# The block diagonal of the second interaction layer written by DMA from ScalarE's queue, and its softmax sums taken over four field blocks

## The chip, the cores and the metric

The kernel runs on one core of a Trainium2 chip. The metric is the device time of one execution in microseconds (us). TensorE, VectorE, ScalarE and GpSimd compute; SyncE only begins transfers. All data are float32.

## The reference

A batch of B = 512 rows picks F = 40 embeddings of K = 32 numbers each from forty tables. Two interaction layers (200 outputs each) and a small MLP follow. Cut to what matters:

```python
res = inputs                               # B, 40, 32
for wq, wk, wv, cw in params:              # two layers
    phi = einsum('bfk,bgk->bkfg', inputs * wk, res * wq)
    alpha = softmax(phi, axis=2)           # over the 40 fields f
    x = alpha * transpose(inputs * wv, (0, 2, 1))[:, :, :, None]
    out = einsum('bkc,cj->bjk', x.reshape(B, K, -1), cw[0])
    outs.append(out); res = out            # g: 40 in layer 0, 200 in layer 1
z = concatenate(outs, axis=1).sum(axis=-1) # sum over k
y = relu(relu(concat([z, dense]) @ W1 + b1) @ W2 + b2) @ W3
```

In layer 1, for each row b and each k, an outer product of 40 by 200 numbers goes through an exponential, is summed over the 40 fields, divided by that sum, weighted and contracted.

## The kernel before, in words

A tile is GROUPS = 4 rows of the batch by 32 values of k, so 128 partitions; there are TILES = 128 tiles. Every engine runs the same loop over steps n from -9 to 138 in its own order, and semaphores tie them. In step n the kernel does layer 1 of tile n (arguments, exponentials, sums), the normalisation and pooling of tile n-1, the transposition and staging of tile n-2, and layer 0 of tiles n+2 to n+4. Octets are eight tiles that share prepared operands (`ways`, `best0`, `wd`).

Layer 1 of a tile: for each of NI = 5 field blocks i, `args1(n, i)` (L710 to L725) writes the outer products of 8 fields by 200 into the PSUM tile `wide` with eight matmuls. Each multiplies a 32-row block of `xr` with a block of `diag`: for each k, 8 field values stand on a diagonal and all else is zero. `wide` has one buffer, so block i+1 waits until ScalarE's `exp1(n, i)` (L554 to L558) has read block i into `e1`. `sums(n, i)` (L727 to L737) adds block i into `sum_ps` with eight matmuls. VectorE takes the reciprocal (L507); SyncE writes it to memory (`inverse`, L285) and reads it back spread over the partitions in four transfers (`inv_bc`, L289); ScalarE's `spread` (L560 to L565) copies each part into `bank_i`; VectorE's `normalise` (L454) multiplies `e1`, and TensorE's `pool1` (L746) and `pool1_late` (L754) contract it in the next step.

The order in ScalarE's step, before: copy of `x0t` (L584), copy of `pooled` (L588), `exp1(n,0)`, `spread(n-1,0)`, copy of z at one step in eight, `exp1(n,1)`, `spread(n-1,1)`, copy of `res` (L606), two copies into `stage` (L613, L616), `exp1(n,2)`, `spread(n-1,2)`, `exp1(n,3)`, `spread(n-1,3)`, `exp1(n,4)`, `xr` (L640), layer 0's exponential (L644). The order in TensorE's step: `turn0` (L697), `pool1(n-2,3)`, `pool1_late(n-2)`, `args1(n,0)`, half of `res0` (L706), `args1(n,1)`, the other half, `turn_pooled` (L763), `args1(n,2)`, `sums(n,0)`, `pool1(n-1,0)`, `args1(n,3)`, `sums(n,1)`, `pool1(n-1,1)`, `args1(n,4)`, `pool1(n-1,2)`, `sums(n,2)`, `sums(n,3)`, `sums(n,4)`. Pieces of z (L783) stand between them. `sum_ps` and `res_ps` share one PSUM bank, `bank_r`.

GpSimd builds `vsel` (L369), the arguments of layer 0 (L379, L383), its weighting (L390), `r1` (L410), and, last in a step, `diag` for the next tile (`spread_diag`, L354 to L360), by a multiplication of `wd` with a mask over all 128 by 1280 elements. `diag` has one buffer, so this waits for the last `args1` of tile n. `xr` has two buffers, `res` nine.

ScalarE begins no transfer in this kernel. All plain transfers are on SyncE's queue, the table gathers on GpSimd's.

Of the kernel before, what the change touches and what calls it, by code (L numbers as in the profile page):

```python
# [2 lines left out]
P = 128  # L3
# [7 lines left out]
KH = K // 2  # L11
# [11 lines left out]
RING = 9  # L23
# [14 lines left out]
IDENT, SEL, MASK_K, MASK_F, SIGN, SELZ, FOLD, CONSTS = 0, 128, 192, 208, 216, 220, 280, 312  # L38
# [42 lines left out]

def build(nc, dram, out):
# [10 lines left out]
    with ExitStack() as ctx:  # L93
# [12 lines left out]
        mask_k = consts[:, MASK_K:MASK_K + KH]  # L106
# [17 lines left out]
        best0_neg = sb("best0_neg", [P, OCT, F])  # L124
# [18 lines left out]
        z_acc = sb("z_acc", [P, 2, G1])  # L143
        zt = sb("zt", [HG + DENSE, 4, B])
# [3 lines left out]
        warm = sb("warm", [P, 1])  # L148
# [8 lines left out]
        def piece_of(flat, j):  # L157
# [8 lines left out]
                      piece_of(diag[:, :, :, :, :].rearrange("p h i k f -> p (h i k f)"), 0)]  # L166
        spare_homes = [piece_of(spare[:, 6 * B:], j) for j in range(6)]
# [55 lines left out]
        diag_ready = sem("diag_ready")  # L223
        args1_done = sem("args1_done")
        exp1_ready = sem("exp1_ready")
        sum1_done = sem("sum1_done")
# [108 lines left out]
        def _(pool):  # L335
# [18 lines left out]
            def spread_diag(m):  # L354
                pool.wait_ge(wd_ready, m // OCT + 1)
                need(pool, args1_done, NI * m)
                pool.tensor_tensor(  # L357
                    diag[:, :, :, :, :].rearrange("p h i k f -> p (h i) k f"),
                    wd[m // OCT % 2][:, m % OCT, :, :].rearrange("p h (i f) -> p (h i) f", f=FB).unsqueeze(2).to_broadcast([P, 2 * NI, KH, FB]),
                    mask_k.unsqueeze(1).unsqueeze(3).to_broadcast([P, 2 * NI, KH, FB]), ALU.mult).then_inc(diag_ready, 1)  # L360

# [32 lines left out]
            def step(n):  # L394
# [4 lines left out]
                if n == -1:  # L399
                    spread_diag(0)  # L400
# [38 lines left out]
                if tile(n + 1) and n >= 0:  # L439
                    spread_diag(n + 1)  # L440
# [5 lines left out]
        def _(dve):  # L446
            dve.memset(cw0[PAIRS0 % P:P, TCHUNKS - 1, :], 0.0).then_inc(pads_cleared, 1)
# [16 lines left out]
            def prepare(n):  # L464
# [13 lines left out]
                o = octet_at(n, 6)  # L478
                if o is not None:
                    w = ways[o % 2]  # L480
                    dve.scalar_tensor_tensor(out=best0_neg[:, :, :], in0=w[:, R, :, :], scalar=0.0,
                                             in1=ends[:, 1, :].unsqueeze(2).to_broadcast([P, OCT, F]),
                                             op0=ALU.is_lt, op1=ALU.mult).then_inc(best_parts, 1)
# [53 lines left out]
        def _(act):  # L537
            act.wait_ge(loads_in, LOADS)
            act.activation(warm[:, :], sign, ACT.Exp)
# [20 lines left out]
            def spread(m, b):  # L560
# [4 lines left out]
                act.copy(inv_ps, inv_bc[:, b, :]).then_inc(spread1, 1)  # L565

# [8 lines left out]
            def step(n):  # L575
# [18 lines left out]
                if prev:  # L594
                    spread(n - 1, 0)
                if k is not None:
# [5 lines left out]
                if tile(n + 2):  # L602
                    m = n + 2
                    act.wait_ge(res_done, m + 1)
                    need(act, z0_done, (m - RING + OCT // 2) // OCT + 1 if m >= RING else 0)
                    act.copy(res[:, m % RING, :], res_ps).then_inc(res_copied, 1)  # L606
# [13 lines left out]
                if here:  # L620
                    exp1(n, 2)
                if prev:
# [13 lines left out]
                if tile(n + 1):  # L636
                    m = n + 1
                    act.wait_ge(r1_spread, 2 * (m + 1))
                    need(act, args1_done, NI * (m - 1))
                    act.activation(xr[m % 2][:, :, :], r1_dup[:, :, :], ACT.Relu, scale=sign).then_inc(xr_ready, 1)  # L640
# [7 lines left out]
            def copy_z(k):  # L648
                if z0_tiles(k):
                    act.wait_ge(z0_done, k + 1)  # L650
                    act.copy(z_acc[:, 0, :], z_view[:, 0, 0:G1]).then_inc(z_copied, 1)
                if k >= 2:
                    act.wait_ge(z1_done, PIECES * (k - 1))
# [28 lines left out]
        def _(pe):  # L682
# [27 lines left out]
            def args1(n, i):  # L710
                if i == 0:
                    pe.wait_ge(xr_ready, n + 1)
                    pe.wait_ge(diag_ready, n + 1)
# [5 lines left out]
                for h in range(2):  # L719
                    for b in range(GROUPS):  # L720
                        at_b = slice(b * K, (b + 1) * K)
                        last = pe.matmul(wide[:, b, h * G1:(h + 1) * G1],  # L722
                                         diag[at_b, h, i, :, :].rearrange("p k f -> p (k f)"),
                                         xr[n % 2][at_b, h, :], start=True, stop=True)
                last.then_inc(args1_done, 1)  # L725

            def sums(m, i):  # L727
                pe.wait_ge(exp1_ready, NI * m + i + 1)
                if i == 0:
                    pe.wait_ge(res_copied, min(m + 3, TILES))  # L730
                for h in range(2):
                    for b in range(GROUPS):
                        last = pe.matmul(sum_ps[b * K:(b + 1) * K, :], sel_w[:, h, :],  # L733
                                         e1[m % 2][:, b, i, h * G1:(h + 1) * G1],
                                         start=i == 0 and h == 0, stop=i == NI - 1 and h == 1)
# [61 lines left out]
            def z0_sum(k):  # L797
                now = z0_tiles(k)
                if not now:
                    return  # L800
                need(pe, z_kept, z_kept_before(k))
                pe.wait_ge(res_copied, now[-1][0] + 1)
                seen = set()
                for m, t in now:
                    j = t % GROUPS
# [168 lines left out]
```

## Time and profile before

| | us |
|---|---|
| median of 3 runs | 2715.19 |
| lowest, highest | 2708.16, 2716.65 |
| the profiled execution's own time | 2714.87 |
| its span, first to last instruction | 2713.1 |
| TensorE busy | 2576.8 (95%) |
| VectorE busy | 2012.0 (74%) |
| GpSimd busy | 1920.8 (71%) |
| ScalarE busy | 1830.4 (67%) |

Busy time counts compute instructions; instructions that begin a transfer are not in it and appear in views of their own, as SPq, ACTq or POOLq with an op DMA_DIRECT2D. TensorE's rows are in two parts: PE for matmuls, PEld for weight loads that overlap them. One float32 matmul of the program is two instructions in the trace. The granted clock of TensorE over the span was 0.992 of full speed.

### The profile page before, as it was taken

What the parts mean: (1) busy time and instruction counts of PE and PEld (TensorE: products, weight loads), DVE (VectorE), ACT (ScalarE), POOL (GpSimd) and SP (SyncE); (2) the same over time, 40 slices, a digit from 0 to 9 for tenths busy, and PEclk for the clock granted to TensorE, in tenths of its full rate; (3) what the DMA queues carried; (4) which work ended last, traced back from release to release, by engine and by line L of the source; (5) the groups of instructions that cost most, each with busy time, mean ns of one, the idle gap of its engine ahead of it and who ended that gap; (6) DMA issues with size and microseconds to landing.
All of it is one profiled execution on the core that took longest, in us unless ns stands there. A gap on an engine that the chain in (4) does not pass through costs nothing.

```text
span 2713.1 us, 87131 instructions
## 1 busy us (share of the span) xinstructions
PE 2576.8 (95%) x39316; PEld 1964.6 (72%) x39316; DVE 2012.0 (74%) x1714; ACT 1830.4 (67%) x2141; POOL 1920.8 (71%) x984
## 2 busy tenths in 40 slices
PE   0699999999999999999999999999999999999988
PEld 0577777777777777777777777777777777777765
DVE  0487878777777877878777787877877787787752
ACT  0377777777767777777767767677676777767652
POOL 7878778676778878766768888776776767766620
PEclk9899999999999999999999999999999999999998
DMA  1012233332333333323233333232322323223242
GB/s 36 19 55 58 64 87 92 91 94 81 89 91 88 96 87 88 95 87 93 86 86 90 89 99 88 80 97 87 93 85 82 93 82 102 86 86 104 85 133 96
DMA packets 136287, 231.77 MB, mean 85 GB/s; under 512 B 16635, under 2 KB 103483, under 8 KB 135916
## 3 DMA queue, kind: packets, MB, share of 16 engines
q1 hardware_dynamic: 130796, 223.56, 27.8%
q8 instruction: 310, 5.08, 0.8%
q0 software_dynamic: 5120, 2.63, 0.7%
q14 instruction: 61, 0.50, 0.1%
HBM read 213.02 MB, written 13.11 MB: 83 GB/s over the span
## 4 chain that ended last, share of the span: by engine, by line
PE 82%; DMA 5%; ACT 5%; DVE 3%; POOL 3%; issue 1%; ACTq 0%; POOLq 0%
PE wide L722 19%; PE bank_r L706 19%; PE bank_r L733 16%; PE bank_q L746 12%; PE wide L697 6%; PE bank_z L783 4%; ACT e L558 4%; DMA inverse<-inv 3%; DMA inv_bc<-inverse 3%; PE bank_q L754 2%; DVE e L454 2%; PE bank_q L763 2%; POOL rows L343 1%; DVE inv L507 1%; ACT x0t L584 1%
## 5 line engine op out<-in xcount | busy, mean ns | idle before, releaser
L454 DVE TENSOR_TENSOR e<-e,bank_i 128x2000 f32<-128x2000 f32 x512 | 1145.5, 2237 | 421.9 <-ACT bank_i L565 421.2
L558 ACT ACTIVATE e<-wide 128x1600 f32<-128x1600 f32 x640 | 964.6, 1507 | 293.0 <-PE wide L722 289.4
L722 PE MATMUL wide<-xr,diag 32*128 32x200 f32 x10240 | 616.5, 354 | 36.3 <-ACT e L558 17.7
L706 PE MATMUL bank_r<-cw,x0t 128*128 128x200 f32 x3328 | 636.6, 343 | 3.3 <-ACT x0t L584 3.3
L706 PEld LDWEIGHTS bank_r<-cw,x0t 128*128 128x128 f32 x3328 | 558.2, 191 | 64.4 <-issue 60.3
L722 PEld LDWEIGHTS wide<-xr,diag 32*128 32x128 f32 x10240 | 421.7, 185 | 222.7 <-issue 114.0
L733 PE MATMUL bank_r<-e,consts 128*32 128x200 f32 x10240 | 511.2, 335 | 6.0 <-ACT res L606 5.4
L565 ACT COPY bank_i<-inv_bc 128x400 f32<-128x400 f32 x512 | 254.5, 497 | 333.6 <-DMA inv_bc<-inverse 177.5
L357 POOL TENSOR_TENSOR diag<-wd,consts 128x1280 f32<-128x1280 f32 x128 | 307.2, 2400 | 223.6 <-PE wide L722 223.1
L390 POOL TENSOR_TENSOR x_pad<-x_pad,ways 128x1600 f32<-128x1600 f32 x128 | 462.5, 3613 | 1.5 <-DVE x_pad L515 1.5
L746 PE MATMUL bank_q<-e,vsel 128*32 128x200 f32 x8192 | 448.5, 337 | 2.4 <-ACT stage L616 2.4
L369 POOL TENSOR_TENSOR vsel<-vt,mask_w 128x320 f32<-128x320 f32 x128 | 103.6, 810 | 444.4 <-PE bank_q L754 444.4
L733 PEld LDWEIGHTS bank_r<-e,consts 128*32 128x32 f32 x10240 | 309.1, 110 | 148.3 <-issue 68.8
L383 POOL TENSOR_TENSOR x_pad<-x_pad,ways 128x1600 f32<-128x1600 f32 x128 | 374.0, 2922 | 10.0
L379 POOL TENSOR_TENSOR x_pad<-ways,best 128x1600 f32<-128x1600 f32 x128 | 369.3, 2885 | 7.7 <-PE wide L697 4.2
L746 PEld LDWEIGHTS bank_q<-e,vsel 128*32 128x32 f32 x8192 | 240.8, 110 | 114.2 <-issue 55.4
L507 DVE RECIPROCAL inv<-bank_r 128x200 f32<-128x200 f32 x128 | 180.2, 1408 | 148.3 <-PE bank_r L733 148.3
L584 ACT COPY x0t<-wide 128x1664 f32<-128x1664 f32 x128 | 198.0, 1547 | 128.5 <-PE wide L697 128.5
L511 DVE TENSOR_REDUCE sum<-x_pad 128x40 f32<-128x1600 f32 x128 | 225.7, 1763 | 30.9 <-ACT x_pad L644 30.9
L515 DVE TENSOR_TENSOR x_pad<-x_pad,bank_i 128x1600 f32<-128x1600 f32 x128 | 233.1, 1821 | 4.5
L697 PE MATMUL wide<-consts,x_pad 128*128 128x128 f32 x1664 | 211.2, 278 | 25.6 <-POOL x_pad L390 21.6
L697 PEld LDWEIGHTS wide<-consts,x_pad 128*128 128x128 f32 x1664 | 180.8, 142 | 65.9 <-issue 57.6
(77 smaller groups left out, 1769.4 us busy)
## 6 DMA issues: line engine op xcount, KB each, us to landing
inv_bc<-inverse SPq DMA_DIRECT2D x512, 200.0 KB, 3.2
cw<-in_cw SPq DMA_DIRECT2D x303, 312.5 KB
inverse<-inv SPq DMA_DIRECT2D x128, 100.0 KB
rows<-in_tbl,ids_sb POOLq DMA_INDIRECT x160, 2.5
e<-in_cw SPq DMA_DIRECT2D x6, 312.5 KB
x_pad<-in_cw SPq DMA_DIRECT2D x4, 312.5 KB
cw<-in_cw SPq DMA_DIRECT2D x1, 1200.0 KB
cw<-in_w SPq DMA_DIRECT2D x1, 800.0 KB
```

What stands on the lines that cost most here:

```text
L357: pool.tensor_tensor(diag[:, :, :, :, :].rearrange("p h i k f -> p (h i) k f"), wd[m // OCT % 2][:, m % OCT, :, :].rearrange("p h (i f) -> ...
L379: pool.tensor_tensor(x0[m % 2], w[:, A, m % OCT, :].unsqueeze(1).to_broadcast([P, F, F]), best0[m // OCT % 2][:, m % OCT, :].unsqueeze(2). ...
L383: pool.tensor_tensor(x0[m % 2], x0[m % 2], w[:, R, m % OCT, :].unsqueeze(2).to_broadcast([P, F, F]), ALU.mult).then_inc(args0_ready, 1)
L390: pool.tensor_tensor(x0[m % 2], x0[m % 2], ways[m // OCT % 2][:, V, m % OCT, :].unsqueeze(1).to_broadcast([P, F, F]), ALU.mult).then_inc(w ...
L454: dve.tensor_tensor(part, part, inv_ps.unsqueeze(1).to_broadcast([P, NI, 2 * G1]), ALU.mult).then_inc(norm1_ready, 1)
L558: act.activation(e1[n % 2][:, :, i, :], wide[:, :, 0:2 * G1], ACT.Exp).then_inc(exp1_ready, 1)
L565: act.copy(inv_ps, inv_bc[:, b, :]).then_inc(spread1, 1)
L697: last = pe.transpose(wide_x0t[:, c * P:(c + 1) * P], x0_pad[m % 2][:, c * P:(c + 1) * P], ident)
L706: last = pe.matmul(res_ps, x0t[:, c, :], cw0[:, c, :], start=c == 0, stop=c == TCHUNKS - 1)
L722: last = pe.matmul(wide[:, b, h * G1:(h + 1) * G1], diag[at_b, h, i, :, :].rearrange("p k f -> p (k f)"), xr[n % 2][at_b, h, :], start=Tru ...
L733: last = pe.matmul(sum_ps[b * K:(b + 1) * K, :], sel_w[:, h, :], e1[m % 2][:, b, i, h * G1:(h + 1) * G1], start=i == 0 and h == 0, stop=i ...
L746: last = pe.matmul(pooled_view[j * K:(j + 1) * K, 0, 0:G1], vsel[:, b, 2 * j + h, :], e1[m % 2][:, b, j, h * G1:(h + 1) * G1], start=b == ...
```

## The change

`diag` gets two buffers of [128, 10, 16, 8], which VectorE clears once at the start. From then on only the diagonal is written: ScalarE begins sixteen transfers a tile, one for each k modulo 16, each over 8 partitions and with ten pieces of 8 floats on each of them. They stand in ScalarE's step between `spread(n-1,0)` and `exp1(n,1)`. GpSimd's `spread_diag` goes; in its place it adds block 0 and block 1 of `e1` into `e1_two`, between L383's and L390's work. TensorE's `sums` go over blocks 2, 3, the added pair and 4. `res0` is in three parts (6, 5 and 2 of its 13 chunks), the last behind `args1(n,2)` where `sums(n,0)` stood; the copy of `res` moves behind `exp1(n,2)`. To make room, `xr` has one buffer, `res` five, `best0_neg` lies in `z_acc` (with waits for that), and the layer-0 part of z is summed every four tiles instead of every eight.

```diff
-RING = 9
+RING = 5
@@ build
-        xr = [sb(f"xr{i}", [P, 2, G1]) for i in range(2)]
-        diag = sb("diag", [P, 2, NI, KH, FB])
+        xr = sb("xr", [P, 2, G1])
+        diag = [sb(f"diag{i}", [P, 2 * NI, KH, FB]) for i in range(2)]
+        e1_two = sb("e1_two", [P, GROUPS, 2 * G1])
@@ gpsimd
-            def spread_diag(m):
-                pool.wait_ge(wd_ready, m // OCT + 1)
-                need(pool, args1_done, NI * m)
-                pool.tensor_tensor(diag ... wd ... mask_k ..., ALU.mult).then_inc(diag_ready, 1)
...
                     below0_times_r(n + 4)
+                    if tile(n):
+                        pool.wait_ge(exp1_ready, NI * n + 2)
+                        need(pool, two_summed, n)
+                        pool.tensor_tensor(e1_two[:, :, :], e1[n % 2][:, :, 0, :], e1[n % 2][:, :, 1, :], ALU.add).then_inc(two_ready, 1)
                     weigh0(n + 3)
...
-                if tile(n + 1) and n >= 0:
-                    spread_diag(n + 1)
@@ vector
+            for i in range(2):
+                dve.memset(diag[i][:, :, :, :], 0.0).then_inc(diag_cleared, 1)
...
-                    need(dve, diag_ready, OCT * (o - 1))
+                    for i in range(2):
+                        need(dve, diag_in[i], 16 * KH * OCT * (o - 1) // 2)
@@ scalar
+            def spread_diag(m):
+                act.wait_ge(wd_ready, m // OCT + 1)
+                need(act, args1_done, NI * (m - 1))
+                for k in range(KH):
+                    act.dma_start(diag[m % 2][k::KH, :, k, :],
+                                 wd[m // OCT % 2][k::KH, m % OCT, :, :].rearrange("p h (i f) -> p (h i) f", f=FB)).then_inc(diag_in[m % 2], 16)
...
                 if prev:
                     spread(n - 1, 0)
+                if n == -1:
+                    act.wait_ge(diag_cleared, 2)
+                    spread_diag(0)
+                if tile(n + 1):
+                    if n >= 0:
+                        spread_diag(n + 1)
...
-                if tile(n + 2):
-                    m = n + 2
-                    act.wait_ge(res_done, m + 1)
-                    act.copy(res[:, m % RING, :], res_ps).then_inc(res_copied, 1)
...
                 if here:
                     exp1(n, 2)
+                if tile(n + 2):
+                    m = n + 2
+                    act.wait_ge(res_done, m + 1)
+                    need(act, z0_done, (m - RING + GROUPS) // GROUPS if m >= RING else 0)
+                    act.copy(res[:, m % RING, :], res_ps).then_inc(res_copied, 1)
@@ tensor
             def args1(n, i):
                 if i == 0:
                     pe.wait_ge(xr_ready, n + 1)
-                    pe.wait_ge(diag_ready, n + 1)
+                    pe.wait_ge(diag_in[n % 2], 16 * KH * (n // 2 + 1))
...
             def sums(m, i):
-                pe.wait_ge(exp1_ready, NI * m + i + 1)
-                if i == 0:
+                if i == 1:
+                    pe.wait_ge(two_ready, m + 1)
+                else:
+                    pe.wait_ge(exp1_ready, NI * m + i + 1)
+                if i == 2:
                     pe.wait_ge(res_copied, min(m + 3, TILES))
...
-                    res0(n + 2, TCHUNKS // 2, TCHUNKS)
+                    res0(n + 2, 6, 11)
...
                     args1(n, 2)
-                    sums(n, 0)
+                if tile(n + 2):
+                    res0(n + 2, 11, TCHUNKS)
...
                     args1(n, 3)
-                    sums(n, 1)
+                    sums(n, 2)
...
-                    sums(n, 2)
                     sums(n, 3)
+                    sums(n, 1)
                     sums(n, 4)
```

## Rows read from the trace of the kernel before

**Rows 1.** The page, busy time of each engine over the span.
```profile
PE 2576.8 (95%) x39316; PEld 1964.6 (72%) x39316; DVE 2012.0 (74%) x1714; ACT 1830.4 (67%) x2141; POOL 1920.8 (71%) x984
```

**Rows 2.** Windows: PE, PEld, DVE, ACT, POOL busy us (instructions), clock, DMA share, GB/s.
```profile
1000.00:1500.00 500.00, 497.11 (x7706) 379.62 (x7702) 394.77 (x336) 358.30 (x417) 369.73 (x186) 1.00 0.31 89
```

**Rows 3.** Groups of instructions, 500 to 2500 us: busy, mean ns | idle before.
```profile
L357 POOL TENSOR_TENSOR diag<-wd,consts 128x1280 f32<-128x1280 f32 x101 | 242.3, 2399 | 169.9 <-PE wide L722 169.6
...
L733 PE MATMUL bank_r<-e,consts 128*32 128x200 f32 x8012 | 398.9, 335 | 4.3 <-ACT res L606 3.8
...
L706 PE MATMUL bank_r<-cw,x0t 128*128 128x200 f32 x2612 | 495.6, 341 | 0.0
...
L379 POOL TENSOR_TENSOR x_pad<-ways,best 128x1600 f32<-128x1600 f32 x101 | 291.6, 2887 | 0.0
...
L390 POOL TENSOR_TENSOR x_pad<-x_pad,ways 128x1600 f32<-128x1600 f32 x100 | 361.3, 3613 | 0.0
```

**Rows 4.** Waits, 500 to 2500 us: total us, times, longest.
```profile
PE wide L722 <- ACT e L558: 1.4, 3, 0.8
...
ACT e L558 <- PE wide L722: 220.0, 353, 1.2
ACT bank_i L565 <- DMA inv_bc<-inverse: 128.7, 97, 3.4
```

**Rows 5.** Chain that ended last, in order of time: start us, us, what.
```profile
1295.56 2.07 PE bank_r L733 x48
...
1299.10 2.53 DMA inverse<-inv
...
1301.64 3.32 DMA inv_bc<-inverse
...
1305.04 0.51 ACT bank_i L565
```

**Rows 6.** Timeline of one step: start us, us, engine, instructions.
```profile
1301.00 0.96 PE L722 MATMUL wide<-xr,diag 32*128 32x200 f32 x16
...
1301.89 2.30 PE L706 MATMUL bank_r<-cw,x0t 128*128 128x200 f32 x12
...
1305.47 1.50 ACT L558 ACTIVATE e<-wide 128x1600 f32<-128x1600 f32 x1
...
1308.01 0.96 PE L722 MATMUL wide<-xr,diag 32*128 32x200 f32 x16
...
1314.91 2.21 PE L733 MATMUL bank_r<-e,consts 128*32 128x200 f32 x48
...
1320.58 0.96 PE L722 MATMUL wide<-xr,diag 32*128 32x200 f32 x16
```

**Rows 7.** SyncE's transfer instructions at the start: start us, us.
```profile
1.79 0.42 SPq L265 DMA_DIRECT2D field_w<-in_field_w  x1
2.26 0.42 SPq L266 DMA_DIRECT2D field_d<-in_field_d  x1
...
7.44 0.42 SPq L268 DMA_DIRECT2D field_t<-in_field_t  x1
```

**Rows 8.** SyncE's lines with transfers: ns of one min/median/max.
```profile
L285 SPq DMA_DIRECT2D inverse<-inv x128: 617/625/705, 126.3 to 2660.2; - x128
...
L280 SPq DMA_DIRECT2D cw<-in_cw x300: 282/289/697, 131.4 to 2675.0; - x150
...
L330 SPq DMA_DIRECT2D out<-inv_bc x1: 242/242/242, 2711.5 to 2711.5; - x1
```

**Rows 9.** Landing time in the view of the tile inv_bc.
```profile
DMA to landing us min/median/max: 3.0/3.2/3.8
```

**Rows 10.** Timeline of TensorE, 100 to 113 us, before the loop is full.
```profile
107.16 1.72 PE L722 MATMUL wide<-xr,diag 32*128 32x200 f32 x16 [4.83 <-ACT x0t L584]
108.81 4.00 PE L706 MATMUL bank_r<-cw,x0t 128*128 128x200 f32 x12
```

**Rows 11.** Windows around it, the same columns as before.
```profile
100.00:110.00 10.00, 5.17 (x39) 4.46 (x38) 4.32 (x7) 4.89 (x5) 9.92 (x5) 0.77 0.00 0
```

More of the change, by code:

```diff
@@ L79, in z0_tiles, with z0_half @@
     return [(m, m - (OCT * k - OCT // 2)) for m in range(OCT * k - OCT // 2, OCT * k + OCT // 2) if tile(m)]
+def z0_half(n):
+    q, r = divmod(n + 2, GROUPS)
+    return q if r == 0 and 1 <= q <= TILES // GROUPS else None
 def build(nc, dram, out):
@@ L143, in build @@
         z_acc = sb("z_acc", [P, 2, G1])
+        best0_neg = z_acc[:, :, :].rearrange("p r g -> p (r g)")[:, 0:OCT * F].rearrange("p (t f) -> p t f", f=F)
         zt = sb("zt", [HG + DENSE, 4, B])
@@ L165, in build @@
         late_homes = [piece_of(vt[:, :, :].rearrange("p i q -> p (i q)"), 0),
-                      piece_of(diag[:, :, :, :, :].rearrange("p h i k f -> p (h i k f)"), 0)]
-        spare_homes = [piece_of(spare[:, 6 * B:], j) for j in range(6)]
+                      piece_of(diag[0][:, :, :, :].rearrange("p i k f -> p (i k f)"), 0),
+                      piece_of(diag[1][:, :, :, :].rearrange("p i k f -> p (i k f)"), 0)]
+        spare_homes = [piece_of(spare[:, 6 * B:], j) for j in range(5)]
         last_homes = early_homes + first_layer_homes + late_homes + spare_homes
@@ L222, in build @@
         xr_ready = sem("xr_ready")
-        diag_ready = sem("diag_ready")
+        diag_cleared = sem("diag_cleared")
+        diag_in = [sem(f"diag_in{i}") for i in range(2)]
         args1_done = sem("args1_done")
         exp1_ready = sem("exp1_ready")
+        two_ready = sem("two_ready")
+        two_summed = sem("two_summed")
         sum1_done = sem("sum1_done")
@@ L732, in sums @@
                     for b in range(GROUPS):
-                        last = pe.matmul(sum_ps[b * K:(b + 1) * K, :], sel_w[:, h, :],
-                                         e1[m % 2][:, b, i, h * G1:(h + 1) * G1],
-                                         start=i == 0 and h == 0, stop=i == NI - 1 and h == 1)
+                        part = e1_two[:, b, :] if i == 1 else e1[m % 2][:, b, i, :]
+                        last = pe.matmul(sum_ps[b * K:(b + 1) * K, :], sel_w[:, h, :], part[:, h * G1:(h + 1) * G1],
+                                         start=i == 2 and h == 0, stop=i == NI - 1 and h == 1)
+                if i == 1:
+                    last.then_inc(two_summed, 1)
                 if i == NI - 1:
@@ L795, in selz_w, with z0_sum @@
                 return consts[:, at_t:at_t + OCT_ROWS]
[L797 to L800, printed above, removed]
+            def z0_sum(q):
+                k, half = divmod(q, 2)
                 need(pe, z_kept, z_kept_before(k))
[L802 to L805, printed above, removed]
-                    last = pe.matmul(z_view[j * K:(j + 1) * K, 0, 0:G1], selz_w(t), res[:, m % RING, :],
-                                     start=j not in seen, stop=t >= GROUPS or (m + GROUPS, t + GROUPS) not in now,
+                pe.wait_ge(res_copied, GROUPS * q)
+                for j in range(GROUPS):
+                    m = GROUPS * (q - 1) + j
+                    last = pe.matmul(z_view[j * K:(j + 1) * K, 0, 0:G1], selz_w(GROUPS * half + j), res[:, m % RING, :],
+                                     start=q <= 2, stop=half == 1 or q == TILES // GROUPS,
                                      skip_group_check=True)
-                    seen.add(j)
                 last.then_inc(z0_done, 1)
@@ L870, in step @@
                 if tile(n + 2):
-                    res0(n + 2, 0, TCHUNKS // 2)
+                    res0(n + 2, 0, 6)
                 if here:
```

34 lines of the change are left out of this document (13 added, 21 removed).

## The prediction

> **What bounds the kernel now.** I read the busy times first. Over the whole span TensorE is busy 95% and nothing else is over 75% [rows 1]. In the middle it is tighter: 497.1 of 500 us [rows 2]. GpSimd's `diag` instruction ran 101 times in 2000 us [rows 3], so a step takes 2000 / 101 = 19.8 us, and TensorE has work for nearly all of it. The waits agree: it waited for an exponential 3 times in 2000 us, 1.4 us in all, while ScalarE waited 220.0 us for TensorE's arguments and 128.7 us for the landing of `inv_bc` [rows 4]. TensorE is the bound, ScalarE its servant with idle time.
>
> How much room does that leave? There is a second loop, the one through the sums, and I measure it from the timeline, because the change puts something into it:
> - from the start of `args1(n,2)`, at 1308.01, to the end of the last sums, 1314.91 + 2.21 = 1317.12: 9.11 us [rows 6];
> - from the end of the sums, 1295.56 + 2.07 = 1297.63, over reciprocal, write of `inverse` (2.53) and read of `inv_bc` (3.32), to the start of `spread(n-1,0)` at 1305.04: 7.41 us [rows 5];
> - from there to the start of `exp1(n,1)` at 1305.47: 0.43 us [rows 5, 6];
> - that exponential, 1.50, and 0.04 to hand over (the usual gap to the next matmul): 1.54 us [rows 6].
>
> Together 18.49 us, against a step of 19.8. In the timeline `exp1(n,1)` ends at 1306.97 and `args1(n,2)` starts at 1308.01 [rows 6]: the same 1 us of room, seen directly. Whatever is put between `spread(n-1,0)` and `exp1(n,1)` is free for about 1 us and costs the whole kernel after that.
>
> **The change part by part.**
>
> *The sums.* 8012 instructions took 398.9 us, 0.0498 each [rows 3]. Sixteen fewer a tile take 0.80 us from TensorE's step: 19.8 to 19.0. If TensorE stays the bound that is 0.80 x 128 = 102 us. In the loop through the sums it is nearly nothing: eight matmuls go (-0.80), but two chunks of `res0`, four instructions at 495.6 / 2612 = 0.19 [rows 3], come behind `args1(n,2)` (+0.76). The loop is 18.45 us without the transfers.
>
> *GpSimd.* `diag` (2.40) goes; the addition of 128x1600 elements is nearest to L379 of the same form, 2.89, with L390's 3.61 as its upper end [rows 3]: +0.5 to +1.2 us in a step in which GpSimd is busy 369.73 / 500 x 19.8 = 14.6 us [rows 2]. It is needed only for the last but one group of sums, and by its place behind about 7 us of other work it is done some 10 us into the step, of 19. Cost 0; that work hides it. It delays L390 by 2.9 us, whose result is wanted at the next step's start, and the wait for the last `args1`, which held `diag` back (169.9 us idle [rows 3]), is gone.
>
> *Moved and rearranged.* The copy of `res` comes later, but is used a step later through `r1` and `xr`. `xr` with one buffer waits for the last `args1`, which `exp1(n,4)` ahead of it on ScalarE has waited for already. The ring of five, the sums for z every four tiles, `best0_neg` in `z_acc`: their waits ask for work of an earlier step. The clears run while VectorE waits for its first loads. All together 0, at worst 0.2 us a step either way.
>
> *The sixteen transfers.* ScalarE begins none in the trace, so the price of beginning one comes from SyncE. With no waits between them, SyncE's transfer instructions at the start took 0.42 us and began 0.47 apart (1.79, 2.26), and so they went on up to 7.44: no queue pushed back, but none was cheap either [rows 7]. Others: 0.29 for `cw`, one run a partition over 100 partitions; 0.62 for `inverse`, which like the new ones reads SBUF with its side cut in several dimensions; 0.24 for the single row of the output [rows 8]. The new ones have few partitions, which speaks for less, and three dimensions on one side, which speaks for more. I take the start's 0.42 and its gap of 0.04: 16 x 0.465 = 7.4 us a step. The ends are 16 x (0.29 + 0.04) = 5.3 and 16 x (0.62 + 0.05) = 10.7 us; from below, even the cheapest one in the trace would make 16 x 0.28 = 4.5.
>
> These come on ScalarE in order, and an instruction that begins a transfer keeps those behind it from being started. Queued behind are the copy for z, `exp1(n,1)`, `spread(n-1,1)` and the rest. TensorE waits for `exp1(n,1)` before `args1(n,2)` and VectorE for `spread(n-1,1)`. The idle time of ScalarE (5.7 us of a step) does not take them up: it lies in other places, most of it before the exponentials, which wait for TensorE. So the loop becomes 18.45 + 7.4 = 25.85 us, which is over TensorE's 19.0. What is late next is all of it: VectorE and GpSimd get the same 6 us of slack.
>
> The Trainium skill, "DMA: Bandwidth & Descriptors", section "Issuing engines are not separate DMA queues", says that beginning transfers on several engines saves only sequencer time, which is usually small relative to the DMA itself. By that rule the sixteen would be nearly free and the sum would be that of the first rival; SyncE's rows do not show it as small here, 0.42 us beside a landing of 3.2 us, sixteen times over [rows 7, 9]. In "Why a DMA increments its semaphore by 16 and not by 1" the same page gives 512 sequencer cycles for one such instruction on generations before the one it describes; with the 1.2 GHz that "Advanced Engine Details and Errata", Clock Domains, states for the sequencers of both SP and ACT, that is an estimate of 0.43 us each and 6.8 us for sixteen, and the step would be 25.3 us.
>
> *The data of the transfers.* 1280 runs of 32 bytes a tile, 41 KB. They are asked for a whole step before their use and landing takes 3.2 us [rows 9], so they are hidden; DMA engines are busy 31% [rows 2].
>
> *The clock.* With a step of 25.85 us TensorE does 19.0 us of work, so it stands idle for about 6.8 us in one piece, ahead of `args1(n,2)`. In the filling of the loop, after an idle 4.83 us, eight argument matmuls took 1.72 instead of 0.96 and twelve `res0` instructions 4.00 instead of 2.30 [rows 6, 10], that is, at about the lower level (1.2 GHz) although the granted clock's record averages 0.77 there [rows 11]. If that happens in every step it is 0.76 + 1.70 = 2.5 us, part of it under waits. Ends 0 and 2.5; I take 0.85.
>
> **The sum.** A step of 25.85 + 0.85 = 26.7 us against 19.8: +6.9, times 127 steps that have the transfers = 876 us. The profiled execution took 2714.87 us beside its span of 2713.1, 0.3 below the median of the runs; so 2715 + 876 = 3591, say 3590 us. With the ends: 5.3 without clock loss gives 23.75, +3.95, 3217 us; 10.7 with 2.5 gives 31.65, +11.85, 4220 us.
>
> **The rivals.**
> 1. *Beginning a transfer is cheap on ScalarE* (about 0.05 us, or done beside its compute). Then the loop is 18.45 + 0.8 = 19.25 or less, within a quarter microsecond of TensorE's 19.0, and the kernel is faster: 2715 - 102 = 2613, or 2645 at 19.25. It is the case on the other side. It decides below 0.08 us each: 18.45 + D = 19.8 at D = 1.35, 0.084 a transfer. For it: no row shows ScalarE's price, and it has 5.7 us idle. Against it: not one of SyncE's is under 0.24. 14%.
> 2. *In between*: part of the price overlaps the work already given to ScalarE, or one costs 0.1 to 0.25. D of 1.3 to 4 gives 19.75 to 22.45, 2709 to 3052 us. For it: compute already started can run on beside the first ones, which is at most `spread`'s 0.5 us. 8%, of which 2% within 0.3% of before.
> 3. *The clock falls in every step, and more than once*: besides 2.5 us, the arguments and sums in the loop at the lower level. With D = 7.4 and half of the 9.1 us between `args1(n,2)` and the last sums doubled, 25.85 + 4.5 = 30.4 us, 4060 us. For it: 25% idle where today there is under 1%. The skill's "TensorE: Matmul & The Clock Gate", What's actually happening, says that activity releases the throttle and that idle time brings it back; this rival is where that rule bites each step. 12%.
> 4. My forecast, 5.3 us of issue with no clock loss to 10.7 with 0.85 (18.45 + 10.7 + 0.85 = 30.0), 3217 to 4010: 66%.
>
> So faster 0.14, within 0.3% 0.02, slower 0.84 (0.3%, 8 us, is about what a measurement here tells from no change). The likeliest case's own range is 3217 to 4010; the one that should hold 8 in 10 goes down into rival 2 and up into rival 3: 2950 to 4080.
>
> **What would show it.** On ScalarE's queue, sixteen DMA_DIRECT2D a step, 0.3 to 0.65 us each, standing between `spread` and `exp1`; TensorE's busy share near 75%, with one idle piece of 6 to 7 us before `args1(n,2)`, released by ScalarE's exponential; 16 fewer instructions a tile on the line of the sums; `res0` in 12, 10 and 4; the addition on GpSimd at 2.9 us without anybody waiting for it; and stretches of lower granted clock. The prediction is wrong if the sixteen take under 1.3 us together (then TensorE stays the bound at 19.0), or if `exp1(n,1)` starts right behind `spread(n-1,0)` while they are being begun, or if TensorE's wait is for `diag` itself.

## The result and the profile after

The changed kernel takes 4122.18 us (median of 4 runs, 4113.38 to 4130.21) against 2713.05 us (4 runs): 1.519 times as long, 95% interval 1.517 to 1.521. That is slower, as forecast, and by the mechanism forecast, with two of its terms priced too low: the time is 42 us above the stated range and 530 us above the predicted 3590. The profiled execution spans 4117.5 us.

The page of the changed kernel, busy time of each engine, answers to [rows 1]; the windows line answers to [rows 2].

```profile
PE 2811.7 (68%) x37268; PEld 2072.8 (50%) x37268; DVE 2042.0 (50%) x1716; ACT 1822.6 (44%) x2141; POOL 2069.1 (50%) x984
```
```profile
1500.00:2500.00 1000.00, 699.68 (x9348) 517.05 (x9348) 515.22 (x435) 455.39 (x534) 523.40 (x247) 0.83 0.22 60
```

ScalarE computes almost exactly as long as before (1822.6 against 1830.4 us), and its share fell from 67% to 44%. Hardly any work was added, and every engine waits more. GpSimd's busy time rose by 148 us, since its addition takes longer than the multiplication that it replaces. TensorE's rose by 235 us although it has 2048 instructions fewer, and its granted clock in the middle of the run is 0.83 where it was 1.00.

Who waits for whom, 500 to 3500 us (97 steps), answers to [rows 4]:

```profile
POOL e_two L407 <- ACT e L563: 905.2, 97, 11.4
PE wide L741 <- ACT e L563: 904.2, 97, 11.5
ACT e L563 <- issue: 834.9, 85, 10.4
ACT e L563 <- PE wide L741: 449.1, 385, 2.9
...
ACT bank_i L570 <- DMA inv_bc<-inverse: 122.2, 94, 3.5
```

TensorE now waits 9.3 us in every step for one exponential. That exponential waited for "issue", which means that the page names no releaser. The timeline shows what stood there (start us, us, engine, what), and answers to [rows 6]:

```profile
2010.37 1.71 PE L741 MATMUL wide<-xr,diag 32*128 32x200 f32 x16 [9.13 <-ACT e L563]
...
2012.01 1.70 PE L725 MATMUL bank_r<-cw,x0t 128*128 128x200 f32 x4
...
2013.64 1.56 PE L770 MATMUL bank_q<-e,vsel 128*32 128x200 f32 x16
...
2021.51 0.86 PE L756 MATMUL bank_r<-e,consts 128*32 128x200 f32 x16
...
2029.65 0.50 ACT L570 COPY bank_i<-inv_bc 128x400 f32<-128x400 f32 x1 [1.08 <-DMA inv_bc<-inverse]
2029.73 10.21 ACTq L576 DMA_DIRECT2D diag<-wd  x16
...
2039.99 1.50 ACT L563 ACTIVATE e<-wide 128x1600 f32<-128x1600 f32 x1 [9.84 <-issue]
```

Sixteen transfers take 10.21 us to begin, and `exp1(n,1)` starts 0.05 us after the last. The loop of the prediction can be read off here: `args1(n,2)` 2010.37 to the end of the sums 2022.37 is 12.00 us; to the start of `spread`, 7.28; to the start of the exponential, 10.34; to the next `args1(n,2)`, at 2041.55, 1.56. Together 31.18 us. A single step misleads in one point: TensorE has eight or sixteen instructions for z in the first stretch, depending on the step. So here are the means of all steps between 400 and 2560 us, read from the timelines in the same way, with the run e5_clock_held from below beside them (us):

| stretch | before | changed | e5_clock_held |
|---|---|---|---|
| `args1(n,2)` to the end of the sums | 9.34 | 11.75 | 9.35 |
| to the start of `spread` | 7.36 | 7.38 | 7.29 |
| to the start of `exp1(n,1)` | 0.56 | 10.40 | 10.53 |
| to the next `args1(n,2)` | 2.67 | 1.56 | 6.32 |

In a view of the tile `diag`, one transfer (ns, min/median/max):

```profile
L576 ACTq DMA_DIRECT2D diag<-wd x206: 609/611/627, 1999.8 to 2380.4; - x103
```

### The profile page after: what moved, and what is told of

Same layout as the page of the kernel before. It is cut to its first block, busy times and chain, and to the rows that moved or that the text cites. A ratio compares the mean times of both kernels' runs of the same rounds, so it can differ in the third digit from the quotient of the medians.

```text
span 4117.5 us, 85250 instructions
## 1 busy us (share of the span) xinstructions
PE 2811.7 (68%) x37268; PEld 2072.8 (50%) x37268; DVE 2042.0 (50%) x1716; ACT 1822.6 (44%) x2141; POOL 2069.1 (50%) x984
## 3 DMA queue, kind: packets, MB, share of 16 engines
q10 hardware_dynamic: 180224, 5.31, 2.3%
## 4 chain that ended last, share of the span: by engine, by line
PE 37%; ACTq 30%; DMA 17%; ACT 6%; DVE 4%; issue 3%; POOL 2%; POOLq 0%
ACTq L576 30%; PE wide L741 11%; DMA inv_bc<-inverse 9%; PE bank_q L770 9%; PE bank_r L756 9%; DMA inverse<-inv 8%; ACT e L563 5%; PE bank_r L725 5%; DVE inv L512 4%; PE bank_z L807 2%; POOL rows L351 1%; PE bank_z L838 0%; PE wide L845 0%; POOL x_pad L383 0%; POOL x_pad L379 0%
## 5 line engine op out<-in xcount | busy, mean ns | idle before, releaser
L741 PE MATMUL wide<-xr,diag 32*128 32x200 f32 x10240 | 726.8, 405 | 1213.5 <-ACT e L563 1199.0
L741 PEld LDWEIGHTS wide<-xr,diag 32*128 32x128 f32 x10240 | 501.1, 216 | 1431.8 <-ACT e L563 1276.2
L407 POOL TENSOR_TENSOR e_two<-e 128x1600 f32<-128x1600 f32 x128 | 458.5, 3582 | 1219.5 <-ACT e L563 1219.5
L725 PE MATMUL bank_r<-cw,x0t 128*128 128x200 f32 x3328 | 764.4, 380 | 3.3 <-ACT x0t L596 3.3
L725 PEld LDWEIGHTS bank_r<-cw,x0t 128*128 128x128 f32 x3328 | 618.7, 211 | 122.7 <-issue 118.8
L770 PE MATMUL bank_q<-e,vsel 128*32 128x200 f32 x8192 | 525.7, 382 | 2.6 <-ACT stage L629 2.3
L390 POOL TENSOR_TENSOR x_pad<-x_pad,ways 128x1600 f32<-128x1600 f32 x128 | 462.1, 3610 | 3.3 <-DVE x_pad L520 3.3
L383 POOL TENSOR_TENSOR x_pad<-x_pad,ways 128x1600 f32<-128x1600 f32 x128 | 372.1, 2907 | 10.0
L756 PE MATMUL bank_r<-e,consts 128*32 128x200 f32 x6144 | 334.3, 335 | 0.1
L756 PEld LDWEIGHTS bank_r<-e,consts 128*32 128x32 f32 x6144 | 186.7, 110 | 84.3 <-issue 33.2
L716 PE MATMUL wide<-consts,x_pad 128*128 128x128 f32 x1664 | 211.1, 278 | 24.1 <-POOL x_pad L390 20.2
```

What stands on the lines that cost most here:

```text
L383: pool.tensor_tensor(x0[m % 2], x0[m % 2], w[:, R, m % OCT, :].unsqueeze(2).to_broadcast([P, F, F]), ALU.mult).then_inc(args0_ready, 1)
L390: pool.tensor_tensor(x0[m % 2], x0[m % 2], ways[m // OCT % 2][:, V, m % OCT, :].unsqueeze(1).to_broadcast([P, F, F]), ALU.mult).then_inc(w ...
L407: pool.tensor_tensor(e1_two[:, :, :], e1[n % 2][:, :, 0, :], e1[n % 2][:, :, 1, :], ALU.add).then_inc(two_ready, 1)
L716: last = pe.transpose(wide_x0t[:, c * P:(c + 1) * P], x0_pad[m % 2][:, c * P:(c + 1) * P], ident)
L725: last = pe.matmul(res_ps, x0t[:, c, :], cw0[:, c, :], start=c == 0, stop=c == TCHUNKS - 1)
L741: last = pe.matmul(wide[:, b, h * G1:(h + 1) * G1], diag[n % 2][at_b, h * NI + i, :, :].rearrange("p k f -> p (k f)"), xr[at_b, h, :], sta ...
```

## The experiments

Steps below are the mean distance of `xr` instructions between 400 and 2560 us: 19.94 us in the kernel before, 31.07 in the changed one. The edits are against the changed kernel unless they say otherwise.

**e1_sync: SyncE begins the sixteen.**

```diff
@@ sync
             for n in range(1, TILES + 1):
                 spread_inverse(n - 1)
+                if tile(n + 1):
+                    spread_diag(n + 1)      # the same sixteen, sp.dma_start
...
@@ scalar
...
-                        spread_diag(n + 1)
```

> The changed kernel with the same sixteen transfers a tile begun by SyncE, right behind the four reads of inv_bc, instead of by ScalarE. Theory (the loss is ScalarE's queue held for 10.2 us a step): ScalarE is free again, TensorE is the bound at 19.0 us a step, 2610 to 2650 us. Rival (the transfers themselves or the diagonal's late landing cost): the time stays above 3500 us. Second rival: SyncE becomes late with the pieces of cw1, which now stand behind 10.2 us of other transfers: 2680 to 2900 us, with TensorE waiting on the line of z.

Measured 2789.2 us, ratio 1.025 [1.022, 1.029]. 1333 us of the loss go when ScalarE no longer begins the transfers, though the same transfers move the same bytes. So it is not their data or landing: the first rival falls. But no gain either. TensorE waited for ScalarE's exponential and copies, and for pieces of cw1 (the weights for z) only 3.4 us. Waits, 500 to 2500 us:

```profile
PE wide L747 <- ACT e L575: 60.9, 70, 3.0
PE bank_q L776 <- ACT stage L635: 22.3, 12, 2.0
...
PE bank_z L813 <- DMA cw<-in_cw: 3.4, 3, 1.7
...
SPq L297 <- DMA inverse<-inv: 290.3, 98, 5.5
```

SyncE's wait for the write of `inverse` to land is 3.0 us in the mean (290.3 / 98), where it was 2.1 in the kernel before; the write is now begun right behind the sixteen and the pieces of cw1. The second rival had the right queue and the right range, but the wrong victim.

**e2_gpsimd_diag: the change without its transfers.** GpSimd's old `spread_diag` in one buffer, at the end of its step, beside the addition.

```diff
+                if tile(n + 1) and n >= 0:
+                    spread_diag(n + 1)      # pool.tensor_tensor, as before
...
@@ scalar
...
-                        spread_diag(n + 1)
```

> The changed kernel without the transfers: GpSimd makes the diagonal by its multiplication at the end of its step, as before, in one buffer, and also adds the two field blocks. So only the sums over four groups, the moved res0 and res and the small rings are left of the change. Theory (the rest of the change is worth its 0.8 us a step): TensorE bound, 2610 to 2650 us. Rival (GpSimd, at 14.6 + 3.6 = 18.2 us a step plus its waits, becomes the bound): 2700 to 2850 us, with TensorE waiting for diag or x_pad.

Measured 2730.9 us, ratio 1.006 [1.004, 1.008], in the rival's range. So the rest of the change, which I had priced at -0.8 us a step, brings nothing in this company. Waits, 500 to 2500 us:

```profile
PE bank_q L775 <- ACT stage L634: 24.4, 12, 2.1
PE wide L746 <- POOL diag L367: 20.1, 26, 2.6
```

Two things took the gain. GpSimd, now busy 91% of this stretch, is late with `diag` in one step of four. And once in eight tiles a step takes 22.5 us in the mean, where it takes 20.2 in the kernel before: the second instruction for `best0` moved into the step of the first one's sum, so VectorE reaches the normalisation later, `spread(n-1,1)` waits for it, and behind that on ScalarE stand the copy into `stage` and `exp1(n,2)`. Its price is in both this kernel and e1_sync, whose same step takes 22.5 us in the mean.

**e3_eight: half the transfers.**

```diff
-                for k in range(KH):
+                for k in range(8):
...
```

> The changed kernel with only eight of the sixteen transfers (half of the diagonal stays zero). Theory (a straight price of 0.638 us each on ScalarE's queue, on a loop of 18.15 us, and a loss of 2.5 us a step by the lower clock that needs the long idle piece): 18.15 + 5.1 = 23.25 us a step without clock loss, 3150 us, up to 25.75 and 3470 us with it. Rival (a fixed cost of the transfers, not their number): near 4100 us.

Measured 3444 us (one run). Timeline of e3_eight:

```profile
2006.18 5.09 ACTq L576 DMA_DIRECT2D diag<-wd  x8
...
2013.40 1.72 PE L741 MATMUL wide<-xr,diag 32*128 32x200 f32 x16 [4.61 <-ACT e L563]
```

Steps of 25.76 us: from 16 to 8 transfers the step falls by 5.3 us for 5.1 us of issue. The straight price stands, and so does most of the clock loss (23.25 would be the step without it): behind an idle piece of 4.3 us in the mean, `args1(n,2)` still ran at the lower level in 68 of 82 steps.

**e4_one_run: a simpler target.**

```diff
-                    act.dma_start(diag[m % 2][k::KH, :, k, :],
-                                 wd[...][k::KH, m % OCT, :, :].rearrange("p h (i f) -> p (h i) f", f=FB))
+                    act.dma_start(diag[m % 2][k::KH, :, :, :].rearrange("p i k f -> p (i k f)")[:, 0:2 * F],
+                                 wd[...][k::KH, m % OCT, :, :].rearrange("p h f -> p (h f)"))
```

> The changed kernel with its sixteen transfers to a contiguous place of each partition: one run of 320 bytes a partition instead of ten of 32 (the diagonal is not made). Theory (the price of beginning one follows the dimensions of its two sides, 0.42 us as SyncE's simple ones): D = 16 x 0.465 = 7.4 instead of 10.2, 3700 to 3800 us. Rival (the price is one of ScalarE's queue or of the few partitions, whatever the form): 0.61 us each, 4120 us.

Measured 4099 us (one run). One transfer takes 0.581 us instead of 0.611. The ten pieces a partition cost 0.03 us; the theory that a simple form would cost 0.42 falls. The half microsecond saved in each step does not show in the step, which stays at 31.04 us: the stretch from `args1(n,2)` to the end of the sums takes 12.2 us instead of 11.75, for a reason that was not looked into.

**e6_forms: the price by itself.** Eighteen transfers at the start of the kernel before, on ScalarE's queue and then on SyncE's.

```diff
+            for at in (0, 80):
+                act.dma_start(flat[0::16, at:at+80], consts[0::16, 0:80]).then_inc(forms_act, 16)
...
+            for at in (...):
+                act.dma_start(flat[0:32, at:at+80], dram['cw0'][0:32, 0:80]).then_inc(forms_act, 16)
```

> The kernel before with eighteen more transfers at its very start on ScalarE's queue and then the same on SyncE's, two each of nine forms (into e1 before it is used): 8 partitions in steps of 16 with one run or ten, 8 next to each other, 1, 16 and 128 partitions from SBUF; 8, 32 and 100 partitions from memory. Theory A (the price is that of ScalarE's queue): ScalarE's are all near 0.58 to 0.61 us and SyncE's of the same form 0.3 to 0.45. Theory B (the price is that of the form): both queues pay the same for the same form, and 8 partitions out of SBUF cost 0.58 on both. Theory C: an SBUF source costs more than a memory source, whatever the partitions.

Two of each form, ns min/median/max, in one run of 2715.9 us. Ten runs on 8 partitions out of SBUF, 1 partition and 128 partitions out of SBUF, 100 partitions and 32 partitions from memory; ScalarE (ACTq) and SyncE (SPq):

```profile
L567 ACTq DMA_DIRECT2D e<-consts x2: 622/626/631, 17.3 to 18.0; - x2
...
L571 ACTq DMA_DIRECT2D e<-consts x2: 578/592/606, 20.1 to 20.7; - x2
...
L575 ACTq DMA_DIRECT2D e<-consts x2: 612/617/622, 22.6 to 23.2; - x2
...
L579 ACTq DMA_DIRECT2D e<-in_cw x2: 315/339/363, 25.0 to 25.3; - x2
...
L581 ACTq DMA_DIRECT2D e<-in_cw x2: 351/392/432, 25.7 to 26.1; - x2
...
L285 SPq DMA_DIRECT2D e<-consts x2: 597/614/631, 32.8 to 33.5; - x2
...
L289 SPq DMA_DIRECT2D e<-consts x2: 575/581/587, 35.6 to 36.2; - x2
...
L299 SPq DMA_DIRECT2D e<-in_cw x2: 326/374/422, 41.0 to 41.3; - x2
```

Theory C holds for these forms, and so does the half of theory B that says that both queues pay the same; theory A falls. From SBUF into SBUF a transfer takes 0.58 to 0.73 us to begin (the very first one of the series 1.16), for 1 partition as for 128, on either queue; from memory into SBUF, with plain sides, 0.29 to 0.49, and one 0.73. The row of before that was nearest was the write of `inverse`, an SBUF source, with 0.625 [rows 8]; I had taken the start's loads from memory with 0.42 [rows 7]. The source alone does not sort every row of the kernel before. The store of the output, one row out of SBUF into memory, took 0.24 [rows 8]; the read of `inv_bc`, from memory with a repeating source, 0.6; and three small loads from memory at the start 0.58, 0.68 and 0.71. What makes these cheap or dear was not tried.

**e5_clock_held and e9_clock_held_32: TensorE kept busy in its idle piece.** The extra matmuls write into the bank in which `res0` is accumulating, and these two kernels do not compute the reference's numbers; that the one comes from the other is likely and not shown.

```diff
+                if here and n < TILES - 2:
+                    for _ in range(64):        # 32 in e9
+                        pe.matmul(bank_r[:, G1:256], ident, ident[:, 0:256 - G1], start=True, stop=True)
                 if here:
                     args1(n, 2)
```

> The changed kernel with 64 matmuls more in each step, on columns of bank_r that nothing uses, ahead of args1(n,2): they fill TensorE's idle piece of 9.1 us and compute nothing that is used. Theory (the sixteen transfers cost 28.5 us a step by their place and the lower clock behind the idle piece the other 2.5 of 31.0): the args1(n,2), res0 and pool1 behind it take 0.96, 0.94 and 0.88 us instead of 1.71, 1.70 and 1.56, the step is 28.5 us and the run 3800 us. Rival (the clock costs nothing on the path): 4100 us or more.

Measured 4432 us (one run), far above the theory. It lies in the rival's range, but for a reason of its own: the 64 matmuls took 14.4 us and ran 5.3 us past the exponential. The part behind them is clean (timeline of e5_clock_held):

```profile
2001.29 0.96 PE L741 MATMUL wide<-xr,diag 32*128 32x200 f32 x16
2002.18 0.94 PE L725 MATMUL bank_r<-cw,x0t 128*128 128x200 f32 x4
...
2003.06 0.89 PE L770 MATMUL bank_q<-e,vsel 128*32 128x200 f32 x16
...
2009.55 0.86 PE L756 MATMUL bank_r<-e,consts 128*32 128x200 f32 x16
```

The same instructions that took 1.71, 1.70 and 1.56 us behind the idle piece take 0.96, 0.94 and 0.89. From `args1(n,2)` to the end of the sums it is 9.12 us here, a step with eight instructions for z, and 9.35 in the mean of all steps, where the changed kernel has 11.75 and the prediction had 9.07 without clock loss. So the lower level (1.2 GHz) behind the idle piece costs 2.4 us a step on the path. TensorE's busy time agrees: counted from the start of one matmul to that of the next, idle time left out, it is 21.7 us a step in the changed kernel and 19.25 in e12_split below, which has the same instructions at the full clock.

> e5_clock_held with 32 matmuls in place of 64, 7.2 us of the idle piece of 9.1 (64 took 14.4 us and stood in the way for 5.3 us of a step of 33.5, which leaves 28.2). Theory (the lower clock costs what is left between 28.4 us and the changed kernel's 31.0): TensorE's clock stays up, the step is 28.2 to 28.7 us and the run 3760 to 3830 us. Rival (the missing 2.5 us are not the clock's): 4050 us or more.

Measured 4123 us (one run), steps of 31.10: the theory's number missed. Timeline of e9_clock_held_32:

```profile
2007.83 7.25 PE L900 MATMUL bank_r<-consts 128*128 128x56 f32 x64
...
2018.78 1.72 PE L741 MATMUL wide<-xr,diag 32*128 32x200 f32 x16 [3.70 <-ACT e L563]
```

With 3.7 us of idle left behind the 7.25 us of matmuls the clock fell in this step. In the mean of all steps TensorE was idle for 2.5 us there, and `args1(n,2)` ran at the lower level in 54 of 67. So this run did not do what it was meant to; its time lies in the rival's range, but the rows show the clock down, so it says nothing against e5_clock_held. It does show that filling most of the piece is not enough here.

**e7_placed: four groups of four.**

```diff
                 if here:
                     exp1(n, 0)
+                    some_diag(n, 0)     # transfers 0 to 3 for tile n + 1; so behind exp1(n,1), (n,2), (n,3)
...
-                if tile(n + 1):
-                    if n >= 0:
-                        spread_diag(n + 1)
```

> The changed kernel with the sixteen transfers of a step not in one piece but in four groups of four, behind exp1(n,0), exp1(n,1), exp1(n,2) and exp1(n,3). Theory (it is capacity as well as place: ScalarE's 14.1 us of compute and 10.2 us of transfers fill 24.3 us, plus some 2 us of waits that stay): 26 to 27 us a step, 3500 to 3600 us. Rival 1 (only the place was wrong, ScalarE's idle time takes the groups up): below 2850 us. Rival 2 (place makes no difference): 4100 us.

Measured 2746.4 us (one run), 1376 us less than the changed kernel, with all sixteen still on ScalarE's queue. My theory of capacity is refuted outright: 14.1 us of compute and 10.2 of issue do not add up to 24.3, because they overlap. Timeline of e7_placed:

```profile
1301.07 1.50 ACT L563 ACTIVATE e<-wide 128x1600 f32<-128x1600 f32 x1
1301.45 1.89 ACTq L576 DMA_DIRECT2D diag<-wd  x3
...
1309.71 1.50 ACT L563 ACTIVATE e<-wide 128x1600 f32<-128x1600 f32 x1 [0.47 <-PE wide L746]
1309.77 3.31 ACTq L576 DMA_DIRECT2D diag<-wd  x4
```

A transfer is being begun while the exponential ahead of it in the queue computes. Only what stands behind the group waits.

**e13_one_piece_earlier: grouping or place.** One piece, but behind `exp1(n,0)` and ahead of `spread(n-1,0)`.

> The changed kernel with its sixteen transfers still in one piece, but behind exp1(n,0) and ahead of spread(n-1,0) instead of behind it. Theory (beginning a transfer runs beside compute that ScalarE has already been given, and what counts is what is queued behind the piece): it starts 2.5 us earlier, beside the 1.5 us exponential and the wait for inv_bc; the rest, some 7.7 us, still stands ahead of exp1(n,1); 28.5 to 29 us a step, 3810 to 3880 us. Rival 1 (in one piece the place makes no difference): 4100 us. Rival 2 (grouping is nothing, only the place behind an exponential matters): below 2900 us.

Measured 3820.9 us (one run), steps of 28.7, as the theory has it. Timeline of e13_one_piece_earlier:

```profile
1998.78 1.50 ACT L563 ACTIVATE e<-wide 128x1600 f32<-128x1600 f32 x1 [0.80 <-PE wide L741]
1998.84 10.26 ACTq L576 DMA_DIRECT2D diag<-wd  x16
2009.22 0.50 ACT L570 COPY bank_i<-inv_bc 128x400 f32<-128x400 f32 x1 [8.94 <-issue]
```

The first transfer begins 0.06 us after the exponential, and the copy behind the piece waits until the last is done. A piece of 10.2 us hides only what lies beside the work ahead of it and the wait that was there anyway: this place makes the step 2.3 us shorter. Four pieces of 2.5 to 3.3 us fit beside an exponential of 1.5 us and the wait for TensorE that follows it. The place of the one piece brings 301 us, its splitting over four places the rest.

**e8, e10, e11: the octet step.** In all three VectorE's two instructions for `best0` come behind the normalisation: e10 is e2_gpsimd_diag with that edit, e11 is e7_placed with it, and e8 is e1_sync with it and with the last four of SyncE's transfers behind the pieces of cw1.

```diff
-                o = octet_at(n, 5)         # best0_neg and the sum into best0, in prepare(n)
...
                         normalise(n - 1, b)
+                join_best(n)               # the same two instructions
```

> e1_sync with two edits: the sum for best0 (two VectorE instructions once in eight tiles) behind the normalisation instead of ahead of it, and the last four of SyncE's sixteen transfers behind the pieces of cw1. Theory (what kept e1_sync from its 19.0 us a step is 2 to 3.5 us in one step of eight, where spread waits for VectorE's octet work, and the write of inverse standing behind pieces of cw1): 2610 to 2690 us. Rival (the loop through the sums, with more traffic on the DMA engines, holds the step above 20 us whatever the order): 2740 to 2790 us.

Measured 2698.0 us, ratio 0.994 [0.992, 0.996], 91 us less than e1: 0.6% less than the kernel before, but above the range given. It has two edits at once, so what each brought is not known. The last four transfers now land late: TensorE waits for `diag` 30.4 us in 2000.

> e2_gpsimd_diag with VectorE's two instructions for best0 behind the normalisation. Theory (that kernel lost the 0.8 us of the sums to one step of eight at 22.3 us, where spread and the second copy stand behind VectorE's octet work, and the clock fell behind the wait): that step comes to 19.5, 2731 - 16 x 2.8 = 2686 us. Rival (GpSimd, busy 91%, is the bound of most steps): 2715 to 2731 us.

Measured 2724.3 us, ratio 1.004 [1.003, 1.005]. The rival's range holds: the step of 22.5 us is gone from its place, but another of 21.5 us stands beside it and TensorE still waits 24.9 us for GpSimd's `diag`. The dropped multiplication is what gives GpSimd the room to add; with both, the addition is worth nothing.

> e7_placed (four transfers behind each of the first four exponentials on ScalarE) with VectorE's best0 behind the normalisation. Theory (a transfer is begun while ScalarE computes, so of each group's 2.55 us some 1.5 lie beside the exponential ahead of it, and what is left fits the waits; e7's rest is the octet step at 22.5 us): 2690 to 2710 us. Rival (the transfers' part is the whole difference and the octet step just moves on): 2735 to 2750 us.

Measured 2712.4 us, ratio 1.000 [0.999, 1.001], 34 us less than the one run of e7 and 2 above the theory's range. The octet step fell from 22.7 to 20.2 us in the mean.

**e12_split: two queues.** e11_placed_late with two transfers, not four, behind each of the first four exponentials, and the other eight on SyncE behind the reads of `inv_bc`.

> e11 with two transfers behind each of the four exponentials (1.28 us beside 1.5 us of compute) and the other eight on SyncE's queue behind the reads of inv_bc (5.1 us). Theory (each queue then has its price beside work it does anyway, TensorE is the bound at 19.0 to 19.3 us a step): 2620 to 2660 us. Rival (DVE and the loop through the sums hold it): 2690 us and more.

Measured 2656.6 us, ratio 0.979 [0.977, 0.981]: faster than both kernels. Windows, waits, the view of the tile `diag` and groups of e12_split:

```profile
1000.00:1500.00 500.00, 494.48 (x7436) 373.80 (x7431) 397.43 (x344) 364.78 (x428) 409.47 (x189) 1.00 0.34 94
```
```profile
PE wide L761 <- ACT e L578: 10.7, 26, 0.8
```
```profile
L591 ACTq DMA_DIRECT2D diag<-wd x208: 609/610/831, 1001.8 to 1498.7; - x104
```
```profile
L745 PE MATMUL bank_r<-cw,x0t 128*128 128x200 f32 x2674 | 535.0, 345 | 0.0
```

Each transfer is as dear as before, and TensorE is the bound again, with 10.7 us of waiting for exponentials in 2000. The step is 19.43 us, not the 19.0 of the prediction. Counted from start to next start, TensorE's work a step went from 19.78 to 19.25 us. The sums gave back 0.70, not 0.80: one of their instructions starts 0.044 us after the one before it, and the 0.0498 of the prediction holds the overlap of each group with what follows it. And `res0`, in three pieces instead of two, takes 0.19 more: 535.0 / 2674 = 0.200 an instruction where it was 0.190 [rows 3].

## Why the prediction was right and where it was wrong

*The bound and the room.* Right. TensorE was the bound and the loop through the sums had 1 us of room at that place; e12, with its transfers out of that place, is bound by TensorE again, the changed kernel by the loop.

*The place of the price.* Right: TensorE idles 9.3 us in one piece ahead of `args1(n,2)`, for ScalarE's exponential, and not for `diag`.

*The price of a transfer.* The first step that failed. Its term was 16 x 0.465 = 7.4 us; it measured 10.21, 0.638 each with the gap. I weighed 0.42 (loads from memory) and 0.62 (a write out of SBUF) [rows 7, 8] and took the lower because the new ones have few partitions. e6_forms shows that, into SBUF, partitions and runs hardly matter and the source does. The row to take was the one with the same source. A little came back, since the first transfer is begun while `spread` computes: the stretch from `spread` to the exponential became 10.40 us where my terms, 0.43 and 7.4, make 7.83. That is 2.6 us a step.

*The clock.* The second. I took 0.85 of 0 to 2.5 us, arguing that a part would lie under waits. It was 2.4 us, nearly my upper end, all of it on the path: behind the idle piece three groups run at the lower level, and the exponentials wait for them in turn. That is 1.55 us a step. The upper end itself was right for a wrong reason: it counted twelve `res0` instructions (1.70 us), and only four stand behind `args1(n,2)` (0.76); the rest is `pool1` and a piece of z. Another 0.28 us (9.35 in e5_clock_held against my 9.07) comes mostly from the step from which I read the loop: it had eight instructions for z, where most have sixteen (9.11 us against a mean of 9.34). So 26.7 + 2.57 + 1.55 + 0.28 = 31.10, beside the 31.07 measured.

*The range.* Its sum with both ends was 4220 us and would have held the result; I drew it in to 4080. Both errors have one sign. Neither made the other: with eight transfers (e3_eight) the idle piece is 4.3 us, shorter than the 6.8 I forecast, and the stretch behind it takes 11.6 us, so most of the clock's price would have come at my own price of a transfer too.

*"The idle time of ScalarE does not take them up."* Right for this place and wrong as a statement on ScalarE. e7_placed and e11_placed_late show that four groups nearly fit. The time of e11_placed_late cannot be told from the kernel before, but that is not free: TensorE idles 0.6 us of its step, and it is 56 us above e12_split, which has half of them on SyncE. Rival 1's clause "done beside its compute" was true in kind; the chance was rightly low only because of where the change put the piece.

*Is beginning a transfer small?* The Trainium skill, "DMA: Bandwidth & Descriptors", section "Issuing engines are not separate DMA queues", calls the time to begin a transfer usually small relative to the DMA itself. Here 0.61 us is spent sixteen times in a row, and it is 10.2 us of 31.1. The estimate of 0.43 us, from that page's 512 sequencer cycles for earlier generations in "Why a DMA increments its semaphore by 16 and not by 1" and the 1.2 GHz of "Advanced Engine Details and Errata", Clock Domains, of the Trainium skill, lies among what e6_forms measured from memory (0.29 to 0.49, one 0.73) and below all that it measured out of SBUF (0.58 and more).

*The sums and GpSimd.* Of the -0.80 us of TensorE's work, 0.70 was there (16 instructions a tile fewer), and `res0` in three pieces, which I had priced at nothing, took 0.19 of it back; the gain shows in full in e12_split alone. "GpSimd: cost 0" was right for the changed kernel; its addition took 3.58 us, at the upper end of 2.89 to 3.61. "All together 0" for the rearranged rest was wrong by about 2.4 us in one step of eight, seen in e1, e2 and e7 (20.2 us in the kernel before, 22.5 to 22.7 there): I had not looked at what VectorE's merged octet work delays on ScalarE.

## What to carry to other kernels

Price a transfer that a compute engine begins by a row with the same kind of source and target, and count the whole run of them as a wait for everything queued behind: from SBUF into SBUF it is about 0.6 us each here, however small it is. The engine computes what it was given before while it begins them, so put them behind long instructions in pieces no longer than these, and share them with a queue that only waits; with VectorE's octet work moved out of the way, this turned 1.52 times the time into 0.98 times. And when a new wait opens an idle piece on TensorE, add the lower clock behind it at its full price: 2.4 us a step here, and most of that for half the idle piece too.

## What the runs showed of the hardware that I had not expected

Beginning a transfer from SBUF into SBUF costs the same for 1 partition (0.58 to 0.61 us) as for 128 (0.59 to 0.62), on ScalarE's queue as on SyncE's. The 180224 packets of the new queue took 2.3% of the engines' time (page of the changed kernel), so runs of 32 bytes were hardly a load:

```profile
q10 hardware_dynamic: 180224, 5.31, 2.3%
```

TensorE's level fell in 54 of 67 steps of e9_clock_held_32, though it was idle for only 2.5 us in the mean, behind 7.25 us of narrow matmuls.

ScalarE begins transfers while it computes an instruction given to it before: in e13_one_piece_earlier the first of sixteen begins 0.06 us into an exponential of 1.50 us, and the instruction behind them starts 0.12 us after the last.
